# Attention products in two float32r parts of 50 rows, two batches side by side in the array, in place of three bf16 parts of 99 rows

### Which function is being tuned?

```python
# x (2, 2048, 256); 16 heads of 16; 8 experts, the best two of each row
def _L0_attn_ref(x, w_qkv, w_out):
    qkv = jnp.einsum('bsd,ed->bse', x, w_qkv)
    qkv = qkv.reshape(B, S, N_HEAD, 3 * HEAD_DIM).transpose(0, 2, 1, 3)
    q, k, v = jnp.split(qkv, 3, axis=-1)
    q, k = _rope(q, k)
    scores = jnp.einsum('bhqd,bhkd->bhqk', q, k)
    probs = jax.nn.softmax(scores, axis=-1)
    out = jnp.einsum('bhqk,bhkd->bhqd', probs, v)
    out = out.transpose(0, 2, 1, 3).reshape(B, S, HIDDEN)
    return jnp.einsum('bsd,ed->bse', out, w_out)
...
xn = _layernorm(x, axis=-1)
x = x + _L0_attn_ref(xn, w_qkv, w_out) + _L0_ffn_ref(xn, ...)   # float32
```

### What does the change do?

Two batches of one head now form a pair: batch 0 lies in partitions 0 to 63 and batch 1 in 64 to 127, for q as for k. Each takes 48 rows, in two float32r parts (the rounded value and the rest, three products), and two rows for minus the maximum. The queries are taken in halves of 1024, so that a step of one key tile still has four score products, two exponentials and one group of value products. The max products are always those of the next half, four a step, and run over 48 rows. The max products, the turned parts (now float32 transpositions, copied by ScalarE), the turned max rows and the turned output share banks 4, 5 and 7 in a fixed rotation. Minus the maxima are turned as one tile of 64 rows, copied, and placed as rows by four transfers of SyncE. ScalarE, and no longer VectorE, copies the values' accumulator. Each head's output is written straight into rows of tokens, so GpSimd no longer gathers the heads.

```diff
-QPARTS = "hhmmhl"
-KPARTS = "hmhmlh"
-SROWS = len(QPARTS) * HD
-ROWS = SROWS + 3
+NPAIR = NH
+HR = 64
+SROWS = 3 * HD
+ROWS = SROWS + 2
...
+RING = (4, 5, 7)
+VW = HD + 1
...
+def ring_order():
...
+    uses = []
+    for qh in range(2):
+        for kt in range(ST):
+            half, e0 = (qh + 1, 8 + 4 * kt) if kt < ST - 2 else (qh + 2, 4 * (kt - ST + 2))
+            uses += [("M", half, e0), ("M", half, e0 + 1)]
+            if qh == 0 and 1 <= kt <= 8:
+                uses.append(("T", 2, kt - 1))
+            if kt == ST - 2:
+                uses.append(("R", qh + 1, 0))
+            uses += [("M", half, e0 + 2), ("M", half, e0 + 3)]
+            if kt == 1:
+                uses.append(("O", qh - 1, 0))
+    return uses
...
 # SyncE: the max rows
+        def max_rows(n, half, p):
+            sp.wait_ge(s_rc, n + 1)
+            for r in range(B):
+                for j in range(2):
+                    dst, src = rows_of(half, p, r, j)
+                    sp.dma_start(dst, src).then_inc(s_bias, 16)
...
 # GpSimd: the parts
+        def stage(m, p, beside=lambda: None):
...
+            for u in range(4):
+                if not isinstance(m, int) or m > 0 or u > 1:
+                    until(s_tr, 8 * m + 2 * u - 2)
...
+                nc.gpsimd.tensor_copy(part(0).bitcast(F32R), src).then_inc(s_pch, 1)
+                nc.gpsimd.tensor_copy(part(again).bitcast(F32R), src).then_inc(s_pch, 1)
+                until(s_pch, 8 * m + 2 * u + 2)
+                nc.gpsimd.tensor_tensor(part(lo), src, part(0), ALU.subtract).then_inc(s_prt, 1)
...
 # ScalarE
+        def pair(m, p, first=False, last=False):
+            places = ring_places(first, last)
+            for qh in range(2):
+                n = 2 * m + qh
+                for kt in range(ST):
+                    probs(n, kt, 0)
+                    if qh == 0 and 2 <= kt <= 9 and not last:
+                        copy_turned(m + 1, 1 - p, kt - 2, places["T", 2, kt - 2][0])
+                    probs(n, kt, 1)
+                    if kt == 0 and not (first and qh == 0):
+                        copy_out(n - 1)
...
 # TensorE
+        def max_product(half, p, e, dst):
+            t, k, r = e // 8, e // 2 % 4, e % 2
+            q0 = half % 2 * HALF + t * P
+            mm(dst, qT[p][r * HR:r * HR + SROWS, q0:q0 + P], kT[p][r * HR:r * HR + SROWS, k * 512:(k + 1) * 512],
+               start=True, stop=True).then_inc(s_mm, 1)
+
+        def scores(m, p, qh, kt, s):
+            n = 2 * m + qh
             if kt == 0 and s == 0:
-                pe.wait_ge(s_btc, 2 * n + 2)
...
+                pe.wait_ge(s_bias, 64 * (n + 1))
+            if not isinstance(n, int) or n > 0 or kt > 0:
+                pe.wait_ge(s_exp, STEPS * n + 2 * kt + s - 1)
+            q0 = qh * HALF + s * 512
+            for r in range(B):
+                ins = mm(sc[s][:, r * 512:(r + 1) * 512], kT[p][r * HR:r * HR + ROWS, kt * P:(kt + 1) * P],
+                         qT[p][r * HR:r * HR + ROWS, q0:q0 + 512], start=True, stop=True)
             ins.then_inc(s_sco, 1)
...
+            for qh in range(2):
+                for kt in range(ST):
+                    half, e0 = (qh + 1, 8 + 4 * kt) if kt < ST - 2 else (qh + 2, 4 * (kt - ST + 2))
+                    more = half < 2 or not last
+                    if more:
+                        maxima(half, e0)
+                    if qh == 0 and 1 <= kt <= 8 and not last:
+                        turn_parts(m + 1, 1 - p, kt - 1, take("T", 2, kt - 1))
+                    if kt == ST - 2 and (qh == 0 or not last):
+                        turn_rows(2 * m + qh + 1, take("R", qh + 1))
+                    nxt = (m, p, qh, kt + 1) if kt < ST - 1 else (m, p, 1, 0) if qh == 0 else (m + 1, 1 - p, 0, 0)
+                    ahead = kt < ST - 1 or qh == 0 or not last
+                    if ahead:
+                        scores(*nxt, 0)
+                    if more:
+                        maxima(half, e0 + 2)
+                    if kt == 1 and not (first and qh == 0):
+                        turn_out(2 * m + qh - 1, take("O", qh - 1))
+                    if ahead:
+                        scores(*nxt, 1)
+                    values(m, p, qh, kt)
...
 # VectorE
+        def max_read(n, e, held):
+            t, k, r = e // 8, e // 2 % 4, e % 2
+            dve.wait_ge(s_mm, MAXMM * n + e + 1)
+            V.tensor_reduce(mx[:, r, t, k:k + 1], bank[held], AX_X, ALU.max).then_inc(s_mr, 1)
```

More of the change, by code:

```diff
@@ L17 @@
 F32 = mybir.dt.float32
+F32R = mybir.dt.float32r
 BF16 = mybir.dt.bfloat16
@@ L70, with ring_places @@
 CLIP_GATE, CLIP = 20.0, 10000.0
+def ring_order():
[12 more added lines that the diff above has]
+    return uses
+def ring_places(first=False, last=False):
+    uses = ring_order()
+    held = {RING[i % 3]: (k, h - 2, e) for i, (k, h, e) in enumerate(uses)}
+    places = {}
+    for i, use in enumerate(uses):
+        kind, half, _ = use
+        if first and use == ("O", -1, 0) or last and (kind == "T" or kind in "MR" and half > 1):
+            continue
+        bank = RING[i % 3]
+        places[use] = bank, held[bank]
+        held[bank] = use
+    return places
 def program(nc, x, w_qkv, w_out, ln_g, ln_b, router_w, eg, eb, W1, b1, W2, b2, Wo, bo, table, out):
@@ L107, in program @@
     keep = sb("keep", [P, 2, NT])
+    with nc.sbuf_tensor("r3", [P, 8400], F32) as r3:
+        pass
+    turned = sb("turned", [P, 4, S], F32R)
+    tail = sb("tail", [P, 8400 - 4 * S])
     mean, var, rstd, rstd2, t0, t1, t2 = (small[:, i, :] for i in range(7))
@@ L138, in program @@
         gb[i], n = cut(r2, n, BH)
-    qparts, kparts, vbuf, left = [None] * 2, [None] * 2, [None] * 2, [None] * 4
+    stg, vbuf, atT, pexp = [None] * 2, [[None] * 2, [None] * 2], [None] * 2, [[None] * 2, [None] * 2]
     n = 0
     for i in range(2):
[L142 to L146, removed]
-    osb, n = cut(r2, n, 4 * P)
+        stg[i], n = cut(r2, n, HT, P)
+    for i in range(2):
+        for r in range(B):
+            vbuf[i][r], n = cut(r2, n, ST, VW)
+    osb, n = cut(r2, n, 4 * P)
+    for i in range(2):
+        atT[i], n = cut(r2, n, DC, P)
+    for i in range(2):
+        for j in range(2):
+            pexp[i][j], n = cut(r2, n, HALF)
+    mx, n = cut(r2, n, B, HT, 4)
+    mneg, n = cut(r2, n, B, HT)
     rden, n = cut(r2, n, 4, 4)
[L149 to L152, removed]
+    mparts, n = cut(tail, 0, B, 2, HT)
+    mrow, n = cut(tail, n, P)
+    qT = [turned[:, i, :] for i in range(2)]
+    kT = [turned[:, 2 + i, :] for i in range(2)]
     zero, _ = cut(qk[:, NBH // 2:NBH].rearrange("p n t d -> p (n t d)"), 0, ZT * ROW)
@@ L395, in _ @@
         pool.wait_ge(s_dn, NBLK - 1)
[L396 to L401, removed]
+        for i in range(2):
+            nc.gpsimd.memset(stg[i], 1.0).then_inc(s_init, 1)
+            for r in range(B):
+                nc.gpsimd.memset(vbuf[i][r], 1.0).then_inc(s_init, 1)
         pool.wait_ge(s_init, 6)
@@ L409, in until @@
             pool.sem_inc(s_past, 1)
[L411 to L446, removed]
@@ L460, in gather2 @@
                 gather(1, t, s_ga2)
-        tiles(pool, NBH - 4, parts)
+        tiles(pool, NPAIR - 4, stage)
         pool.wait_ge(s_xm, 16 * (NT // 8))
@@ L465, in _ @@
             pool.wait_ge(s_ys[p], 16 * ((NBLK + 1 - p) // 2))
-        parts(NBH - 4, 0, lambda: gather1(0))
-        parts(NBH - 3, 1, lambda: gather1(NT // 2))
+        stage(NPAIR - 4, 0, lambda: gather1(0))
+        stage(NPAIR - 3, 1, lambda: gather1(NT // 2))
         pool.wait_ge(s_ga1, 16 * NT)
[L469 to L484, removed]
+        stage(NPAIR - 2, 0, lambda: gather2(0))
+        stage(NPAIR - 1, 1, lambda: gather2(NT // 2))
     @block.scalar
@@ L593, in _ @@
         expert_block(NBLK - 1, 0, ahead=False)
[L596 to L620, removed]
+        def copy_turned(m, p, j, held):
+            act.wait_ge(s_tr, 8 * m + j + 1)
+            dst = (kT if j < 4 else qT)[p]
+            nc.scalar.copy(dst[:, j % 4 * 512:(j % 4 + 1) * 512], bank[held]).then_inc(s_tc, 1)
+        def copy_out(n):
+            act.wait_ge(s_pv, ST * (n + 1))
+            if not isinstance(n, int) or n > 0:
+                act.wait_ge(s_otr, n)
+            nc.scalar.copy(osb, bank[6]).then_inc(s_oc, 1)
@@ new lines, in probs @@
+        def probs(n, kt, s):
+            act.wait_ge(s_sco, STEPS * n + 2 * kt + s + 1)
+            if not isinstance(n, int) or n > 0 or kt > 1:
+                act.wait_ge(s_pv, ST * n + kt - 1)
+            nc.scalar.activation(pexp[kt % 2][s], sc[s], ACT.Exp).then_inc(s_exp, 1)
+        def pair(m, p, first=False, last=False):
[9 more added lines that the diff above has]
+                        copy_out(n - 1)
@@ L621, in _ @@
+        act.wait_ge(s_yo, NBLK)
+        for j in range(8):
+            copy_turned(0, 0, j, RING[j % 3])
+        for p in range(2):
+            act.wait_ge(s_ys[p], 16 * ((NBLK + 1 - p) // 2))
+        pair(0, 0, first=True)
+        with act.Fori(0, NPAIR // 2 - 1) as i:
```

(260 more changed lines are left out.)

189 lines of the change are left out of this document (74 added, 115 removed).

### What did one profiled run look like?

The page is one execution under the profiler, slowest core; times in us unless marked ns, Lnnn a source line. Parts: engine busy times, 40 slices in busy tenths (PEclk is TensorE's granted clock), DMA queues, the critical chain, the costliest instruction groups (busy, mean ns, idle before and its releaser), DMA issues.

```text
span 2732.4 us, 47317 instructions
## 1 busy us (share of the span) xinstructions
PE 2602.6 (95%) x14486; PEld 1389.8 (51%) x14486; DVE 2071.6 (76%) x4058; ACT 1275.3 (47%) x1531; POOL 418.8 (15%) x716
## 2 busy tenths in 40 slices
PE   5769999999999998999999999999999999999999
PEld 5428888888888883333333333333333333333335
DVE  6755555555555557898998998988988989988973
ACT  3521111111111111666666666666666666666663
POOL 0360000000000011111112112112112111156601
PEclk9889999999999996999999999999999999999999
DMA  6135454544545430000000000100000000023301
GB/s 245 41 135 209 162 178 175 173 172 166 187 166 180 161 127 4 1 1 0 0 0 0 0 0 0 61 0 0 0 0 0 0 0 0 0 31 43 50 1 62
DMA packets 123144, 186.69 MB, mean 68 GB/s; under 512 B 17344, under 2 KB 99168, under 8 KB 122976
## 3 DMA queue, kind: packets, MB, share of 16 engines
q1 hardware_dynamic: 110816, 169.36, 18.1%
q0 software_dynamic: 12288, 16.82, 3.1%
HBM read 153.05 MB, written 33.10 MB: 68 GB/s over the span
## 4 chain that ended last, share of the span: by engine, by line
PE 90%; DVE 4%; POOL 2%; issue 1%; SPq 1%; DMA 1%; ACT 0%; ACTq 0%; DVEq 0%; POOLq 0%
PE bank L832 19%; PE bank L808 18%; PE sc L820 16%; PE sc L736 15%; PE bank L747 10%; PE bank L736 5%; DVE r L1180 3%; PE bank L784 3%; POOL slot_rows L385 1%; POOL slot_rows L391 1%; PE sc L681 1%; PE bank L792 1%; PE sc L721 1%; PE sc L871 1%; DVE r L1224 0%
## 5 line engine op out<-in xcount | busy, mean ns | idle before, releaser
L1180 DVE TENSOR_REDUCE r<-bank 128x1 f32<-128x512 f32 x2048 | 1270.0, 682 | 86.0 <-PE bank L808 81.4
L612 ACT ACTIVATE r<-sc 128x1024 f32<-128x1024 f32 x1024 | 995.7, 1021 | 505.7 <-PE sc L820 505.3
L808 PE MATMUL bank<-r 96*128 96x512 bf16 x2048 | 700.8, 390 | 13.4 <-DVE r L1224 13.0
L820 PE MATMUL sc<-r 99*128 99x512 bf16 x2048 | 604.0, 379 | 0.5 <-ACT r L612 0.5
L832 PE MATMUL bank<-r 128*32 128x512 f32 x4096 | 545.7, 605 | 0.0
L808 PEld LDWEIGHTS bank<-r 96*128 96x128 bf16 x2048 | 164.9, 96 | 600.3 <-DVE r L1180 463.9
L736 PE MATMUL sc<-r 128*128 128x256 f32 x1872 | 425.1, 380 | 2.2 <-ACT r L572 2.2
L583 ACT ACTIVATE r<-r 128x512 f32<-128x512 f32 x156 | 98.3, 630 | 674.0 <-DVE r L1116 674.0
L736 PEld LDWEIGHTS sc<-r 128*128 128x128 f32 x1872 | 356.8, 191 | 51.6 <-ACT r L572 2.9
L820 PEld LDWEIGHTS sc<-r 99*128 99x128 bf16 x2048 | 195.6, 98 | 238.5 <-issue 23.5
L747 PE MATMUL bank<-r 128*128 128x256 f32 x1248 | 275.8, 379 | 2.5 <-DVE r L1130 2.5
(11 more groups left out here) (161 smaller groups left out, 1696.6 us busy)
## 6 DMA issues: line engine op xcount, KB each, us to landing
r<-in_L_ffn_W_dram SPq DMA_DIRECT2D x78, 1024.0 KB, 6.5
r<-in_L_ffn_Wo_dram SPq DMA_DIRECT2D x39, 1024.0 KB, 5.5
slot_rows<-qk SPq DMA_DIRECT2D x13, 771.0 KB, 14.8
r<-slot_rows SPq DMA_DIRECT2D x39, 256.0 KB, 5.4
slot_out<-r SPq DMA_DIRECT2D x39, 256.0 KB, 2.2
r<-in_L_attn_x_dram SPq DMA_DIRECT2D x4, 1024.0 KB, 11.0
qk<-in_L_attn_x_dram SPq DMA_DIRECT2D x4, 1024.0 KB, 9.6
out_dram<-qk SPq DMA_DIRECT2D x16, 256.0 KB, 2.1
```

The lines of the kernel that those rows point to most:

```text
L612: nc.scalar.activation(pexp[s // 2 % 2][s % 2], sc[s % 2], ACT.Exp).then_inc(s_exp, 1)
L808: mm(bank[MAX_BANK[m % 3]], qT[p][0:SROWS, t * P:(t + 1) * P], kT[p][0:SROWS, k * 512:(k + 1) * 512], start=True, stop=True).then_inc(s_mm, 1)
L820: ins = mm(sc[s][:, j * 512:(j + 1) * 512], kT[p][0:ROWS, kt * P:(kt + 1) * P], qT[p][0:ROWS, q0:q0 + 512], start=True, stop=True)
L1180: V.tensor_reduce(mx4[:, 8 * a + t, 2 * b + k:2 * b + k + 1], bank[MAX_BANK[m % 3]], AX_X, ALU.max).then_inc(s_mr, 1)
```

### How fast was the old version?

| | us |
|---|---|
| time, median of 3 runs (2731.2 to 2739.53) | 2732.07 |
| span of the profiled execution | 2732.4 |
| TensorE busy (matmul) | 2602.6 (95%) |
| VectorE busy | 2071.6 (76%) |
| ScalarE busy | 1275.3 (47%) |
| GpSimd busy | 418.8 (15%) |

### What was expected?

VectorE was to replace TensorE as the attention stage's limit: 39.7 us of reductions plus 2.3, 2 and some 2 us make 46 us a head against 50.5; 32 heads give 145 us, hence 2585 us, between 2505 and 2705.

### Faster or slower?

Change in run time: +6.7%.

| | before | after |
|---|---|---|
| time, median, us | 2734.10 | 2918.95 |
| span of the profiled execution, us | 2732.4 | 2926.7 |
| TensorE busy, us | 2602.6 (95%) | 2631.5 (90%) |
| VectorE busy, us | 2071.6 (76%) | 1963.7 (67%) |
| ScalarE busy, us | 1275.3 (47%) | 1328.9 (45%) |

The change made the kernel slower: ratio 1.067 (95% interval 1.065 to 1.070), 185 us. The four executions after took 2907.8 to 2928.5 us, and the profiled one is the longest of them, 194 us above the profiled one of before. In these two the first group of value products of the attention stage starts at 1095.9 us after and at 1093.8 us before, so nearly all of the loss lies behind it.

The account below looks back on a forecast made before the run.

Parts of the forecast that it names:

- VectorE becomes the limit: Attention stage: a key tile's four reductions, 4 x 0.62 = 2.48 us, set the step; 16 steps make 39.7 us a head.
- a float32r product streams as fast as a bf16 one: Condition for the q-k products in the attention stage: TensorE's step is then at most 8 x 0.215 + 1.0 = 2.7 us.
- TensorE's own step: TensorE's time per key tile: at most 2.7 us, about 1.9 us if pairs overlap; something between was expected.
- a half costs 6.3 us beyond its 16 steps: Time a head beyond 39.7 us of reductions: 2.3 us other VectorE work, 2 us max rows, some 2 us shared ring.
- other VectorE work: VectorE's work a head besides reductions: maxima negated, rows copied, output divided; an estimated 2.3 us.
- waiting for the max rows: Before the next half's first scores: max rows pass through a transposition, a copy and four transfers; 2 us a head.
- the shared ring: Three shared banks waiting for ScalarE's copies or TensorE's float32 transpositions; some 2 us a head.
- The way to slower that was named: Float32r products cost two passes without overlap: a step needs 4.4 us, kernel ends near 3450 us; slower overall had chance 0.15.
- a missing overlap: Float32r products at bf16 rate never overlap: turning parts keeps TensorE the limit near 49.5 us a head, about 2700 us.

### Why was the prediction wrong?

The prediction was 2585 us, 0.82 for faster; measured were 2919 us against 2734 us before.

- That VectorE becomes the limit, so that a step of one key tile takes its four reductions, 4 x 0.62 = 2.48 us, and 16 steps 39.7 us: this is the step that failed. VectorE never became the limit: a plain step takes 2.93 us, 46.9 us for 16, 7.2 us more than predicted. The three banks for max products tie the engines into a loop: the fourth max product of a step waits until the first has been read, and the scores, the value products and the next first max product stand behind it in TensorE's order, so that VectorE idles 0.45 us in every such step. With the fourth max product moved behind the second scores, and nothing else changed, the step took 2.69 us. Before the change a step took 2.84 or 3.09 us, 2.96 us on average; the step gained almost nothing.
- That a float32r product streams as fast as a bf16 one, which puts TensorE's own step between 1.9 and 2.7 us: the streaming was right, as pairs in different rows of the array overlap (two score products and the next max product start within 0.23 us). But the wrong thing was priced. In a loop of waits the time from issue to result counts, and a single float32r product took 0.50 us where the bf16 one of the same shape took 0.39, with a pair's weights in 0.18 against 0.10 us. With bf16 q and k alone the kernel took 2776.6 us, 142 us less, and a plain step 2.69 us; the shorter steps are 107 us of that by the trace, and the rest is put down to a clock that stood at half speed for 170 us of the stage and not 334 us. The Trainium skill, "TensorE: Matmul & The Clock Gate", section "Weight-path perf modes — Fast Weight Load (FWL) and DoubleRow", names a fast weight load that is on for 128 weights when the type is not FP32; the trace agrees if float32r counts as FP32 (0.18 to 0.20 us, as for float32 weights of 128 columns, against 0.10 us for bf16).
- That a half costs 6.3 us beyond its 16 steps, 2.3 us for other VectorE work, 2 us of waiting for the max rows and 2 us for the shared ring: mis-sized, as 9.4 us were measured (112.5 us a pair is 56.3 us a half, less 46.9). The wait for the four transfers is as forecast, 1.95 us, but it does not come alone. At the end of it the granted clock often falls from 1.00 to 0.50, in one case for 20 us, in which value products take 1.91 us and not 1.05; in the profiled execution 334 us of the stage ran at 0.50. Without the placement of the rows (and with a tenth of the score in the exponential) the kernel took 2799.1 us, 120 us less, about twice the 62 us of the waits, and 99 us of the stage ran at 0.50. Before the change the clock was 1.00 throughout this stage. The Trainium skill, "DMA: Bandwidth & Descriptors", section "Anatomy of one DMA — SWDGE (gpsimd) path", fits a fixed cost of about 2 us to transfers that GpSimd issues, and puts most of it down to the receipt of the write. The four small transfers here, which SyncE issues, landed within 3.8 us of the first issue, the last of them 1.77 us after its own.
- The two errors make the miss: (7.2 + 3.1) x 32 halves = 330 us, of 334 us between forecast and result. That it comes out so closely is in part luck, as 112.5 us a pair comes from the longest of four executions.
- The prediction did not see that a loop body of two pairs is twice as long as one of two heads. At four of its six returns TensorE stood 1.9 to 2.4 us for nothing that the profile names, at the other two 0.9 and 1.1 us, and transfers of instructions rose from 22 to 105 on one queue. With TensorE's loop written out alone the kernel took 2863.6 us, 55 us less, and these waits were gone; in the profiled executions 33 us of the gain lie in the pairs of the loop.
- The way to slower that was named, two passes per float32r product and about 3450 us, is not what happened; nor did a missing overlap.

The main cause of the outcome: the change bought no time in the step and paid more between the steps. Two heads took 101.1 us before; a pair takes 112.5 us on average. In the profiled executions that makes 15 x 11.4 = 170 us, and the last pair adds 24 us (116.0 us against 91.7 us), 194 us in all; the medians of all executions differ by 185 us. Of the 24 us, some 22 us go with one stretch of 75 us at half clock, as the last pair took 94.0 us in the kernel with TensorE's loop written out, where that stretch was absent. Of a pair, 32 times the plain step are 93.8 us (before 94.8), and the rest rose from 6.3 to 18.7 us: an estimate by step medians gives 3.9 us of waiting for the max rows, some 4.5 us for turning parts in eight steps of 3.52 us or so, 1.9 us for turning the output, 1.5 us for negating the maxima, and about 7 us left for the low clock and the loop's return. Two costs carry the loss: bf16 in place of float32r gives back 142 us and leaves the kernel 1.7% slower than before, no placement of the rows gives back 120 us and leaves it 2.3% slower; both together gave 2685.4 us, faster than before by 1.8%. The costs overlap, in part through the clock, so they do not add. Changing only the order of one max product gave 60 us back, and together with the missing placement 2709.3 us, 0.9% faster than before.

What stays open: why the clock falls at some crossings and not at others, and whether the rows placed one step earlier, with the output unchanged, would keep it up. Neither was tried; nor were fewer transfers for the rows, though the issues of the first three take 2.0 of the 3.8 us from the first issue to the last landing. The trace does show where it fell: at each of the 15 ends of a pair, where TensorE waits for the rows, at 8 of the 16 middles, and nine times more in the steps right behind an end. Behind the six ends at which the loop also returns it stayed at half speed for 10 to 24 us; at all other places but two it came back within 3 to 10 us.

### What carries over to other kernels?

When an engine is busy 95% of a stage, do not put the next engine's busy time in its place as the new step: draw the loop of waits through the shared buffers and add the times from issue to result in it, for products of the new type too. With three buffers and four products a step, as here, what stands behind the last of them in program order sets the idle time of the reader. A new wait of 2 us on TensorE should be priced at about twice its length (120 us for 62 us here), if a trace shows the clock falling at such waits.

### What did the hardware show that was not expected?

- Around a wait of 1.96 us that ended at 1869.5 us the clock fell to 0.50, and it stayed there from 1869.1 to about 1889.6 us, although TensorE was busy 29 of the 36 us from 1862 to 1898 us. In the last pair it stayed at 0.50 for 75 us, with TensorE busy 71.8 of them and without another wait of 1.5 us.
- A float32r product over 48 rows and 512 columns took 0.50 us alone and a bf16 one 0.39 us; with work ahead of it the former also showed 0.39 to 0.40 us, so in these steps its price appears where the weights are not loaded under other work.
- Straight code of 14 pairs ran faster than a loop over two pairs by 55 us, of which some 33 us by the traces lie in those pairs; the transfers of instructions fell from 105 to 78 on one queue.
- Four small transfers issued by SyncE one after the other were 0.68 us apart, so the fourth was issued 2.0 us after the first and landed 1.77 us later.
